# Seven filler products before the input transposes, a value job in halves, pair 5's queries first, another order in the last step

### What does this kernel compute?

```python
x = x + jnp.tanh(g_xattn[0]) * _L0_xattn_ref(_layernorm(x, axis=-1), ctx_768, ...)   # 16 heads of 64, LoRA on q, k, v, o, 508 context rows and 4 extra tokens
x = x + jnp.tanh(g_ffn[0]) * _L0_ffn_ref(_layernorm(x, axis=-1), W1, W2, Wr)          # 8 experts of 512, the best 2 of each row
x = x + jnp.tanh(g_xattn[1]) * _L1_xattn_ref(_layernorm(x, axis=-1), ctx_768, ...)   # 8 heads of 16, 512 context rows
x = x + jnp.tanh(g_ffn[1]) * _L1_ffn_ref(_layernorm(x, axis=-1), ...)                 # six nodes, each an attention of 8 heads; layer norm at the end
```

### Which lines change?

Seven products of 128 columns, whose result is overwritten, stand on TensorE ahead of the input rows' transposes. The value projection of the extra tokens, eight products of four columns each, is split: four of them stay behind unit 20, four move behind unit 21. Pair 5's queries are projected behind unit 14 and its keys behind unit 15, the other way round than before. In the last step, TensorE does the first half of the value products before the last transposes, VectorE copies the first transposed unit before the last row maximum, and an addition to the input rows moves behind the inverse of the sums.

```diff
@@ -86,7 +86,7 @@
 
 LEAD0, LAG0 = 2, 1
 
-FILL_FIRST = 12
+FILL_FIRST, FILL_INPUT = 12, 7
 
 
 
@@ -96,7 +96,7 @@
 
 FOLD_LATER = "lk:1 lq:1"
 JOBS_AT = {0: "v:0 lv:1 v:4 k:2", 1: "v:2", 2: "v:6", 3: "q:2 q:3", 5: "k:3", 7: "lo:0", 8: "lo:1", 9: "k:4",
-           11: "q:4", 12: "v:1", 13: "v:3 v:7", 14: "k:5", 15: "q:5", 17: "k:6 q:6", 20: "v:5 iv:0", 22: "k:7",
+           11: "q:4", 12: "v:1", 13: "v:3 v:7", 14: "q:5", 15: "k:5", 17: "k:6 q:6", 20: "v:5", 21: "iv:0", 22: "k:7",
            23: "q:7", 24: "iw:0"}
 
 OUT_AT = {25: 0, 27: 1}
@@ -653,10 +653,10 @@
                     last = mm(bank, ctx_parts[:, c, 128 * k:128 * k + 128], wv_parts[:, w, :], start=(m == 0), stop=(m == 2))
                 return last
 
-            def ipa_project(bank):
+            def ipa_project(bank, pairs):
 
                 pe.wait_ge(Z["in_iv"], 16)
-                for j in range(PAIRS):
+                for j in pairs:
                     last = mm(bank[:, IPA * j:IPA * j + IPA], wvi[:, 128 * j:128 * j + 128], ctxT[:, SM:S], start=True, stop=True)
                 return last
 
@@ -670,6 +670,8 @@
                 return mm(bank[:, 256:384], bv_wide[:], xwo, start=True, stop=True)
 
             def turn_x(bank):
+                for _ in range(FILL_INPUT):
+                    mm(bank[:, 0:128], down[:, 0, :], up[0][:, 0:128], start=True, stop=True)
                 pe.wait_ge(xn_ready[0], 1)
                 for t in range(TT):
                     last = pe.transpose(bank[:, 128 * t:128 * t + 128], xn[:, t, :], ident)
@@ -694,7 +696,7 @@
                 elif kind == "v":
                     last = project_values(bank, *divmod(n, 2))
                 elif kind == "iv":
-                    last = ipa_project(bank)
+                    last = ipa_project(bank, range(PAIRS // 2, PAIRS))
                 else:
                     last = ipa_out(bank)
                 last.then_inc(Z["job_full"], 1)
@@ -784,6 +786,10 @@
                         inverses0(j)
                 for f in jobs_at(w):
                     job(f)
+                if ("iv", 0) in jobs_at(w + 1):
+                    m = JOB["iv", 0]
+                    pe.wait_ge(*released([f for f in JOBS[:m] if job_bank(JOB[f]) == job_bank(m)][-1]))
+                    ipa_project(ps[:, job_bank(m), :], range(PAIRS // 2))
                 if w in OUT_AT:
                     out_pair(OUT_AT[w])
             for k in range(UNITS0 - LAG0 - 4 * PAIRS + 1, KT):
@@ -1143,8 +1149,8 @@
                         node_keys(r)
                     node_values(r - 1)
             turn(STEPS - 1, 2)
+            r_values(STEPS - 1, 0)
             turn(STEPS - 1, 3)
-            r_values(STEPS - 1, 0)
             inverses(STEPS - 1)
             r_values(STEPS - 1, 1)
             output(STEPS - 1)
@@ -1836,13 +1842,12 @@
                 r_row_max(i, 2)
                 if t == 1 and 1 < r < NODES:
                     key_lo(r)
+                if i == STEPS - 1:
+                    copy_even(i, 0)
                 r_row_max(i, 3)
-                copy_even(i, 0)
                 if i + 1 < STEPS:
+                    copy_even(i, 0)
                     q_stack(i + 1)
-                else:
-
-                    v.tensor_tensor(x2[:, :, :], xs[:, :, :], gb[:, 1, :].unsqueeze(1).broadcast_to((128, TT, D)), ALU.add)
                 if t == 0:
                     value_strips(r - 1)
 
@@ -1864,6 +1869,7 @@
             last_stats(0)
             copy_even(STEPS - 1, 2)
             widen(STEPS - 1)
+            link(v.tensor_tensor(x2[:, :, :], xs[:, :, :], gb[:, 1, :].unsqueeze(1).broadcast_to((128, TT, D)), ALU.add))
             last_scaled(0)
             inverse(STEPS - 1)
             last_rows(0)
```

### Where does the old version spend its time?

The page is one execution under the profiler, slowest core; times in us unless marked ns, Lnnn a source line. Parts: engine busy times, 40 slices in busy tenths (PEclk is TensorE's granted clock), DMA queues, the critical chain, the costliest instruction groups (busy, mean ns, idle before and its releaser), DMA issues.

```text
span 269.6 us, 6064 instructions; the slowest of 8 cores (266.6 to 269.6 us)
## 1 busy us (share of the span) xinstructions
PE 248.7 (92%) x2101; PEld 194.0 (72%) x2101; DVE 198.7 (74%) x492; ACT 177.9 (66%) x507; POOL 107.2 (40%) x184
## 2 busy tenths in 40 slices
PE   2899999999999998999999989998999989898983
PEld 1376655665667575899997867987888878797862
DVE  3577889768667648986658776787787877888774
ACT  2055776767463616578949565778787889887770
POOL 4189934342202195996010000383063443617001
PEclk9999999999889999999999999999999999999998
DMA  6993000000027099700000000000000000000000
GB/s 143 227 318 86 4 1 0 2 0 4 0 75 239 15 318 311 262 2 0 2 1 0 2 0 4 2 0 2 0 4 4 0 2 1 2 1 2 2 1 22
DMA packets 2670, 13.93 MB, mean 52 GB/s; under 512 B 464, under 2 KB 816, under 8 KB 2224
## 3 DMA queue, kind: packets, MB, share of 16 engines
q1 hardware_dynamic: 2640, 13.54, 17.3%
HBM read 13.41 MB, written 0.13 MB: 50 GB/s over the span
## 4 chain that ended last, share of the span: by engine, by line
PE 68%; DVE 13%; ACT 7%; issue 5%; DMA 3%; POOL 1%; SPq 1%; POOLq 0%; DVEq 0%
PE ps L957 10%; PE ps L973 8%; PE ps L744 7%; PE ps L998 6%; PE ps L727 5%; PE ps L716 5%; DMA w_kvc<-in_kc 3%; PE ps L767 3%; PE ps L858 3%; ACT pq L1326 3%; DVE r_nm L1709 2%; PE ps L839 2%; DVE w L1715 2%; DVE k_st L1468 2%; PE ps L755 1%
## 5 line engine op out<-in xcount | busy, mean ns | idle before, releaser
L1326 ACT ACTIVATE pq<-ps,r_nm 128x256 f32<-128x256 f32 (+1 forms) x112 | 55.9, 514 | 4.6 <-DVE r_nm L1709 3.3
L1709 DVE TENSOR_REDUCE r_nm<-ps 128x2 f32<-128x512 f32 (+1 forms) x64 | 43.7, 686 | 9.4 <-PE ps L957 9.2
L957 PE MATMUL ps<-kpad,parts 128*128 128x256 f32 (+1 forms) x224 | 45.6, 321 | 0.2 <-issue 0.2
L973 PE MATMUL ps<-cst,pq 128*128 128x128 f32 x256 | 39.3, 276 | 6.2 <-DVE w L1715 4.9
L1210 ACT ACTIVATE pq<-ps,nm 128x508 f32<-128x508 f32 x32 | 21.9, 686 | 26.8 <-DVE nm L1529 26.8
L973 PEld LDWEIGHTS ps<-cst,pq 128*128 128x128 f32 x256 | 29.0, 141 | 11.8 <-ACT pq L1326 5.7
L957 PEld LDWEIGHTS ps<-kpad,parts 128*128 128x128 f32 x224 | 30.7, 189 | 3.1 <-issue 2.8
L554 POOL TENSOR_SCALAR kpad<-k_hi 32x256 fp32r<-32x256 f32 x40 | 16.3, 408 | 35.3 <-ACT k_hi L1353 32.5
L1332 ACT COPY w<-ps 128x512 f32<-128x512 f32 x32 | 18.9, 590 | 11.7 <-PE ps L973 11.1
L1326 ACT ACTIVATION_READ_ACCUMULATOR pq<-ps,r_nm 128x1 f32 x112 | 23.6, 211 | 0.0
L1715 DVE COPY w<-ps 128x512 f32<-128x512 f32 x32 | 21.9, 684 | 2.2 <-PE ps L973 2.2
(11 more groups left out here) (250 smaller groups left out, 543.6 us busy)
## 6 DMA issues: line engine op xcount, KB each, us to landing
raw<-in_raw SPq DMA_DIRECT2D x1, 3840.0 KB, 22.3
w<-in_w1T SPq DMA_DIRECT2D x1, 2048.0 KB, 9.7
w<-in_w2T SPq DMA_DIRECT2D x1, 2048.0 KB, 9.7
probs<-in_up SPq DMA_DIRECT2D x2, 512.0 KB, 11.6
w_kvc<-in_kc SPq DMA_DIRECT2D x1, 576.0 KB, 9.2
w_qo<-in_w_qo SPq DMA_DIRECT2D x1, 512.0 KB, 14.4
cst<-in_cst SPq DMA_DIRECT2D x1, 449.0 KB, 6.8
w_kvc<-in_w_kv SPq DMA_DIRECT2D x1, 384.0 KB, 11.9
```

Of the source, the lines that this page charges most:

```text
L957: last = mm(ps[:, score_bank(i, u), nk * n:nk * n + nk], qs[:, g, 128 * t:128 * t + 128], all_keys(r, part, 4 * g + j), start=(part == 0), ...
L973: last = pe.transpose(ps[:, 2 + u % 2, 128 * n:128 * n + 128], pq[:, at % 4, 128 * n:128 * n + 128], ident)
L1326: last = a.activation(pq[:, place % 4, nk * n:nk * n + nk], ps[:, score_bank(i, u), nk * n:nk * n + nk], ACT.Exp, bias=r_nm[:, t, h:h + 1] ...
L1709: v.tensor_reduce(r_nm[:, t, 4 * g + at[0]:4 * g + at[-1] + 1], ps[:, score_bank(i, u), :].rearrange("p (n k) -> p n k", n=len(at)), AX.X, ...
```

### How fast was the old version?

| | us |
|---|---|
| time, median of 3 | 273.91 (272.05 to 275.4) |
| the profiled execution: its time | 271.42 |
| the profiled execution: span of the slowest core, core 0 | 269.6 |
| spans of cores 0 to 7 | 269.6, 269.0, 267.7, 267.5, 268.2, 266.9, 268.5, 266.6 |
| mean granted clock of cores 0 to 7 | 0.989, 0.989, 0.996, 0.994, 1.000, 0.995, 1.000, 0.999 |
| TensorE, VectorE, ScalarE, GpSimd busy | 248.7, 198.7, 177.9, 107.2 |

### Did it help?

The edit saved 0.7% of the run time.

| | before | after |
|---|---|---|
| time, median of 20 runs each, us | 272.64 (271.63 to 275.4) | 270.80 (268.72 to 273.19) |
| ratio, with 95% interval | 1 | 0.993 (0.9906 to 0.9954) |
| the profiled execution: its time, and span of its slowest core, us | 271.42, 269.6 (core 0) | 272.18, 270.3 (core 2) |
| spans of cores 0 to 7, us | 269.6 to 266.6, as above | 270.0, 266.8, 270.3, 268.7, 266.6, 266.4, 266.8, 267.1 |

A forecast was written before the change was run, and what follows sets the result against it. The prediction took TensorE, 92% busy, to bound two of the three places changed. Its terms, 0.5 - 0.6 - 1.1 - 0.4 = -1.6 us, led from 273.91 to 272.3 us, 8 times in 10 between 269.9 and 274.4 us.

The forecast's parts named there:

- Fillers: At the start: seven fillers add about 1.7 us on TensorE, partly absorbed by 0.76 us of waiting; charged 0.5 us.
- way to a slower kernel: Fillers run at low clock, 3.4 us, hold back keys and queries over 2 us, dip stays: about 275 us.
- Queries first: First attention: asking for pair 5's queries one unit earlier removes a score product's 0.66 us wait for GpSimd; saves 0.6 us.
- Halves: First attention: splitting the four-column value job avoids a clock dip stretching two units by 1.4 us; counted as 1.1 us saved.
- Last step: Last step: with VectorE's copy and half the value products earlier, the end comes 0.4 us sooner; ScalarE's exponentials still bound it.

### Why was the prediction right on the time and wrong on the sign of one of its four terms?

The main cause of the 1.9 us (0.993, 0.9906 to 0.9954) is in the first attention. Asking for pair 5's queries before its keys takes a wait of 0.89 us from every core, and putting the four-column products in halves takes a stretch at the lower clock, worth 1.5 us, from about every third core. Over all cores and runs, the mean span is 0.95 us longer with the keys first again and 0.81 us longer with the products in one job again. The new last step adds 0.24 us on every core. The fillers, which were charged as a cost, made the slowest core faster.

The forecast was 272.3 us from 273.91, so -1.6 us; measured were 270.80 us from 272.64, -1.9 us by the ratio. In the time itself the forecast is 1.5 us too high, 1.27 us of it because it started from a median of three runs where twenty gave 272.64. That the sum came as near as it did is partly luck: the fillers had the wrong sign, the last step was put too high and the queries too low, and the parts measured alone do not add up to the whole.

- **Fillers, forecast +0.5 us: this step failed, in its sign.** The prediction put the fillers between the input products and the transposes of the input rows on core 0 of the profile before, where the one ended at 11.60 us and the rows were ready at 11.39 us; there they would stand in the way. But three other cores of the same profile idled 1.3 to 2.3 us in all between the input products and the first query product, because their inputs came late. On such cores the fillers take TensorE time that is free; on cores whose inputs come early they delay the first key product, by up to 1.8 us. Put alone into the kernel before, they gave 0.9962 (0.9932 to 0.9991), 1.0 us; the change without them stands at 0.9965, with them at 0.993 and 0.9916 in two measurements. Over all cores the mean span gains only 0.23 and 0.19 us by them, so what they bring is brought on the slowest core. The forecast's way to a slower kernel, fillers at the low clock for 3.4 us, did not come: they took 1.72 us.
- **How the fillers help: by keeping the clock up, as far as the runs show.** In eight traces of seven kernels, 64 cores in all, the clock fell to 0.50 behind the first products on seven cores, and these had idled 1.36 to 2.99 us between the input products and the first query product. Of the 52 cores that idled 1.00 us or less, none fell; five idled 1.24 to 2.32 us and kept the clock. A core that fell lost 1.1 to 1.4 us up to its first unit's transposes. With fillers 5 of 48 cores idled over 1.2 us, without them 7 of 16. That fits a saving on the slowest core, whose inputs come late. In the traces alone the falls are too few to show it (4 of 48 cores with fillers, 3 of 16 without, none in the one trace of the kernel before). The list of every run's cores says more. In the four traces of experiments with the halves in, every core that fell has a mean granted clock of 0.991 or less over its span, and every other 0.994 or more. By this mark (0.993 or less), 15 of 64 cores fell without the fillers, and in each of the eight runs the slowest core was one of them; with the fillers 29 of 264 fell, and the slowest core was one of them in 23 of 33 runs. The mark is indirect, since these lists do not say where in the span the clock was low.
- **Queries first, forecast -0.6 us: right in mechanism, too small.** The prediction saw a score product wait for GpSimd's doubling of pair 5's queries and asked for these one unit earlier. With the old order put back, the stretch from the first unit's transposes to the extra tokens' output job takes 58.12 to 58.21 us on all cores instead of about 57.25 us. The prediction took the 0.66 us that the trace gives as idle time. That is counted from the modelled end of the transposes, 0.60 us behind their start, while the next product normally starts 0.35 us behind it. From start to start the wait costs 0.89 us.
- **Halves, forecast -1.1 us: right.** The prediction blamed the eight products of four columns for the fall of the clock behind them. With the products in one job again, the dip came back on three of eight cores and the kernel took 271.46 us, 0.9977; over the traces, 8 of 24 cores dip with one job and 0 of 40 with halves. The dip costs 1.5 us on a core that has it, and halves cost nothing on one that has not. The two stretched units (1.63 us to 2.17 and 2.56 us) are 1.47 us together; the forecast said 1.4 us, and came to 1.1 us by two cores at full clock, of which one ended 1.1 us before the slowest and the other 1.4 us.
- **Last step, forecast -0.4 us: right in mechanism, mis-sized.** The last value product comes 0.24 us nearer to the last scores, the same on every core. The prediction saw transposes wait 1.04 us for VectorE's copy, and that wait went (0.27 us now). It counted the half product and the inverse that moved ahead, but the half product now stands on TensorE ahead of the last transposes: the last exponentials start 1.73 us behind the last score group as before (1.72 us), while ScalarE's last copy starts 3.73 us behind it instead of 3.51 us, and that copy is what now ends last: the product waits 0.66 us for it. That the half product is what holds the copy back is read from the order and the times in the trace; no run tests it alone.

On the clock, the Trainium skill ("TensorE: Matmul & The Clock Gate", Part 1, "What's actually happening") says that "the default state is throttled, and activity releases the throttle", with the levels 1.2 and 2.4 GHz. The traces agree on the two levels and on the return to the higher one under work: the granted clock is 0.50 from 16 to 18 us on a core that fell at the start and 1.00 a few us later, and the transposes behind the one job take 1.12 us at the low level and about 0.60 us at the high one.

### What carries over to other kernels?

Where each core waits for its own inputs, read the start on all cores: a cost that the profiled core would bear may fall into idle time on the one that sets the time. Here three of eight cores idled 1.3 to 2.3 us where the profiled one had no room. Measure a wait from start to start against an undisturbed copy of the same pair, since an idle time given behind a modelled end is short by what the two would have overlapped (0.66 us against 0.89 us here). A run of very narrow products can cost nearly as much behind it as in it (1.5 us behind 1.84 us here), and cutting it in two with full-width work between cost nothing in this kernel.

### What did the runs show of the hardware?

TensorE counted as busy for 2.30 of 2.30 us on core 0 before (70.0 to 72.3 us), 16 records of four columns among them, and still its granted clock fell, to 0.57 over the next 4 us. So a low clock follows not only idle time of TensorE: with the same records in two groups of eight, no core of 40 fell here.

In the trace of after, the clock took a third level in a dense stretch. The windows from 122 to 138 us, cores 0, 2 and 4:

```profile
core 0: us, PE busy (x) PEld busy (x) DVE busy (x) ACT busy (x) POOL busy (x), PEclk, DMA share, GB/s
122.00:138.00 16.00, 15.54 (x137) 15.35 (x136) 10.69 (x25) 12.53 (x27) 4.24 (x8) 1.00 0.00 1
...
core 2: us, PE busy (x) PEld busy (x) DVE busy (x) ACT busy (x) POOL busy (x), PEclk, DMA share, GB/s
122.00:138.00 16.00, 16.00 (x124) 16.00 (x124) 9.63 (x24) 11.48 (x23) 3.09 (x6) 0.83 0.00 1
...
core 4: us, PE busy (x) PEld busy (x) DVE busy (x) ACT busy (x) POOL busy (x), PEclk, DMA share, GB/s
122.00:138.00 16.00, 16.00 (x159) 15.58 (x158) 9.66 (x27) 12.09 (x27) 1.75 (x3) 0.94 0.01 2
```

From 124 to 126 us the granted clock is 0.81 on cores 2 to 7 and 1.00 on cores 0 and 1. Cores 2 and 3, which stayed low longest, took 159.95 us from the second attention's first key product to the last score group, where most other cores took about 158.4 us. The trace before and the second trace of the changed kernel have no such stretch, so the change alone does not bring it; whether the kernel before ever has it, its one trace cannot show. The Trainium skill ("TensorE: Matmul & The Clock Gate", Part 1, "Seeing it yourself") tells of a peak-current limit that "takes the whole die" to 13/16 of the clock when at least three of its cores run dense products. The level agrees, 0.81; the reach does not, as two cores of the first die kept 1.00 while the other two had 0.81.
